# Attention, experts and second layer in one block, on eight cores

## What was changed

One block holds all three parts, so the two seams have no barrier. The semaphores of the attention part are cleared by GpSimd once twelve units of the experts are done; a semaphore `fresh` then says that layer 1's can be allocated from them. Chains of small dependent operations share one semaphore. The convolution taps (VectorE), the silu activations and the copies of the gathered tokens (ScalarE) that ended the attention block move into the first steps of the experts. Layer 1's three constant loads (`delta1`, `out1_w`, the last expert weights) and its tap setup move ahead of the seam, with their tiles at an address above those of the experts part. The length for the `If` is read early. The diff, without changes of indentation:

```diff
 def attention_block / attention_part
-        block = ctx.enter_context(nc.Block())
@@ tensor_program
             experts.pe_gather(pe, 1)
-            pe.wait_ge(mixer.gate_took, 2)
@@ scalar_program
             mixer.act_take(act, 5)
-            for j in range(3):
-                mixer.act_silu(act, j)
-            for n in range(KH):
-                experts.act_gathered(act, 0, n)
             for j in range(0, NE0, 2):
                 mixer.act_gates(act, j)
-            for j in range(3, 6):
-                mixer.act_silu(act, j)
@@ vector_program
             nc.vector.tensor_tensor(w_lo, k["w_router"][:], w_hi.bitcast(F32), ALU.subtract)
-            mixer.dve_convolve(dve, 1)
-            mixer.dve_convolve(dve, *mixer.turns[2])
-            mixer.dve_products(dve)
-            mixer.dve_convolve(dve, *mixer.turns[3])
 class Experts0
-        self.ps_ot = (banks[:, 6], banks[:, 7])
+        self.ps_ot = (banks[:, 7], banks[:, 6])
 def experts0_block / experts0_part
-        block = ctx.enter_context(nc.Block())
+    def read_longest(eng):
+        eng.wait_ge(slots.counted, 1)
+        longest[eng] = eng.value_load(k["longest"][0:1], min_val=0, max_val=T)
+    def gpsimd_program(pool):
+        pool.wait_ge(experts.d_made, 12)
+        pool.wait_ge(experts.relued, 12)
+        pool.wait_ge(experts.g_made, 12)
@@ sync_program
             experts.sp(sp, 0, range(experts.RAW, experts.NS))
+        at_end["early"](sp)
@@ tensor_program
             for s in range(experts.STEPS):
+            if s == 2:
+                pe.wait_ge(mixer_in.gate_took, 2)
                 experts.pe_step(pe, 0, s)
+            if s == 1:
+                pe.wait_ge(mixer_in.gate_took, 2)
...
                     pe.wait_ge(experts.ot_taken, NL)
+                pe.wait_ge(mixer_in.silued, len(mixer_in.convs))
+                pe.wait_ge(mixer_in.cps, 1)
...
+            if s == NU - 4:
+                pe.wait_ge(k["fresh"], 1)
@@ scalar_program
-                if s == 0:
-                    for n in range(KH, 2 * KH):
+        for n in range(2 * KH):
                         experts.act_gathered(act, 0, n)
+        for s in range(experts.STEPS):
                 experts.act_step(act, 0, s)
+            if s == 0:
+                mixer_in.act_silu(act, 0)
+            if s == 1:
+                mixer_in.act_silu(act, 1)
+                read_longest(act)
+            if s == 2:
+                for j in range(2, 4):
+                    mixer_in.act_silu(act, j)
+            if s == 3:
+                for j in range(4, 6):
+                    mixer_in.act_silu(act, j)
@@ vector_program
+        mixer_in.dve_convolve(dve, 1)
             for s in range(experts.STEPS):
                 experts.dve_step(dve, 0, s)
+            if s == 0:
+                mixer_in.dve_convolve(dve, *mixer_in.turns[2])
+            if s == 1:
+                mixer_in.dve_convolve(dve, *mixer_in.turns[3])
+                mixer_in.dve_products(dve)
+                read_longest(dve)
...
+        at_end["dve"](dve)
             mixer.dve_sum(dve)
             take_sum(dve, 0)
+        dve.wait_ge(summed, 1)
 def layer1_block / layer1_part
-        block = ctx.enter_context(nc.Block())
@@ sync_program
-            sp.dma_start(scan.delta[:], io["delta1"]).then_inc(scan.delta_loaded, 16)
-            end.sp(sp)
-            experts.sp(sp, range(experts.AHEAD, experts.NS))
+    def early_loads(sp):
+        sp.dma_start(scan.delta[:], io["delta1"]).then_inc(scan.delta_loaded, 16)
+        end.sp(sp)
+        experts.sp(sp, range(experts.AHEAD, experts.NS))
+    def early_dve(dve):
+        mixer.dve_setup(dve)
@@ gpsimd_program
-            nc.gpsimd.memset(experts.g[:, :, FP1:], 0.0).then_inc(experts.g_clear, 1)
             scan.pool_start(pool)
+        pool.wait_ge(xn_made, 1)
+        nc.gpsimd.memset(experts.g[:, :, FP1:], 0.0).then_inc(experts.g_clear, 1)
@@ tensor_program
             keep_warm(nc, banks[:, 2], k["ones"], 6)
-            pe.wait_ge(norm.taken, TT)
+        pe.wait_ge(norm.counted, TT)
@@ vector_program
-            mixer.dve_setup(dve)
             norm.dve_1(dve)
 def program
+        block = whole.enter_context(nc.Block())
+        @block.gpsimd
+        def _(pool):
+            attention["gpsimd"](pool)
+            moe["gpsimd"](pool)
+            nc.clear_and_free_semaphores(used_first)
+            nc.gpsimd.memset(mark[:], 0.0).then_inc(fresh, 1)
+            layer1.update(layer1_part(nc, sb1, semaphores("l1", kept)[0], io, banks, k, out, stored))
+            def early_loads(sp):
+                sp.wait_ge(fresh, 1)
+                layer1["early"](sp)
+            def early_dve(dve):
+                dve.wait_ge(fresh, 1)
+                layer1["dve"](dve)
+            early.update({"early": early_loads, "dve": early_dve})
+            layer1["gpsimd"](pool)
+        @block.tensor
+        def _(pe):
+            attention["tensor"](pe)
+            moe["tensor"](pe)
+            layer1["tensor"](pe)
...
+    nc.clear_and_free_semaphores(kept)
+    nc.all_engine_barrier()
```

More of the change, by code:

```diff
@@ L44 @@
 BLOCKS = SLOTS // P
+HIGH = 86016
 UV0, W0 = 2 * KH * FS0, 2 * KH * FS0 + JS0 * H
@@ L139, with __init__ @@
 class Router:
-    def __init__(self, nc, sb, sem, name, ps, x_t, own, gw, lower, w, X_, TOP, renorm):
+    def __init__(self, nc, sb, sem, chain, name, ps, x_t, own, gw, lower, w, X_, TOP, renorm):
         self.nc, self.ps, self.x_t, self.own, self.gw, self.lower, self.w, self.X_, self.TOP, self.renorm = (
@@ L149, in __init__ @@
         self.gt, self.eq = (sb(name + s, [P, self.tt, X_, X_]) for s in ("_gt", "_eq"))
-        self.logits, self.shifted, self.exped, self.weighed, self.equal, self.before = (
-            sem(f"{name}_{s}") for s in ("logits", "shifted", "exped", "weighed", "equal", "before"))
-        self.chain = Chain(sem(name + "_chain"))
+        self.logits, self.shifted, self.exped, self.weighed = (sem(f"{name}_{s}") for s in ("logits", "shifted", "exped", "weighed"))
+        self.chain = chain
     def pe(self, pe):
@@ L205, with __init__ @@
 class Slots:
-    def __init__(self, nc, sb, sem, ps, router, flag, before, ones, numbers, place, onehot, longest):
+    def __init__(self, nc, sb, sem, chain, ps, router, flag, before, ones, numbers, place, onehot, longest):
         self.nc, self.ps, self.router, self.flag, self.before, self.ones, self.numbers, self.place, self.onehot, self.longest = (
@@ L215, in __init__ @@
         self.ready, self.masked, self.summed, self.placed, self.counted = (sem("sl_" + s) for s in ("ready", "masked", "summed", "placed", "counted"))
-        self.chain = Chain(sem("sl_chain"))
+        self.chain = chain
     def dve_setup(self, dve):
@@ new lines, in attention_part @@
+    ident, eps = k["ident"], k["eps"][:, 0:1]
+    x_res, t_hi, t_lo = (k[s] for s in ("x_res", "t_hi", "t_lo"))
+    xn, hn, h_tok, t_tok = (sb(s, [P, TT, H]) for s in ("xn", "hn", "h_tok", "t_tok"))
+    hn_t, xn_t, t_t = (sb(s, [P, KH, T]) for s in ("hn_t", "xn_t", "t_t"))
+    k_t, v_tok = k["kv"][:, 0:KT * T].rearrange("p (m t) -> p m t", m=KT), k["kv"][:, KT * T:].rearrange("p (t n) -> p t n", t=TT)
+    ident_bf, mask_bf = sb("ident_bf", [P, P], BF16), sb("mask_bf", [P, T + P], BF16)
+    RW = KH * NKV * D
@@ new lines, in attention_part @@
+    in_raw = k["in_raw"][:, 0:KH * PROJ0].rearrange("p (k n) -> p k n", k=KH)
+    order = [("wk", 0), ("wq_tiles", 0), ("wv", 0), ("wq_tiles", 1), ("wo_tiles", 0), ("wq_tiles", 2), ("wo_tiles", 1), ("wq_tiles", 3), ("wo_tiles", 2), ("wo_tiles", 3)]
+    NW = len(order)
+    weights = sb("weights", [P, NW, RW])
+    weights_of = lambda name, g: order.index((name, g))
+    chunk = lambda name, g, n: weights[:, weights_of(name, g)].rearrange("p (a n) -> p a n", n=n)
+    wk, wv = chunk("wk", 0, NKV * D), chunk("wv", 0, NKV * D)
@@ new lines, in attention_part @@
+    wq = lambda u: chunk("wq_tiles", u // UNITS, KH * P)[:, u % UNITS]
+    wo = lambda u: chunk("wo_tiles", u // UNITS, H)[:, u % UNITS]
+    dram_of = lambda name, g: (io[name].rearrange("(k p) n -> p k n", p=P) if name in ("wk", "wv") else
+                               io[name][g * UNITS:(g + 1) * UNITS].rearrange("u p n -> p u n"))
+    ld = [sem(f"ld{i}") for i in range(NW)]
+    (ld_x, ld_small, ld_in0, constants, xn_made, hn_made, x_turned, hn_turned, xn_taken, hn_taken,
+     k_made, k_took, v_made, v_took, h_made, t_made, t_turned, t_taken, t_his, t_los, added, spread) = (sem(s) for s in (
+        "ld_x", "ld_small", "ld_in0", "constants", "xn_made", "hn_made", "x_turned", "hn_turned", "xn_taken", "hn_taken",
+        "k_made", "k_took", "v_made", "v_took", "h_made", "t_made", "t_turned", "t_taken",
+        "t_his", "t_los", "added", "spread"))
@@ new lines, in attention_part @@
+    first_eps, eps_set = sb("first_eps", [P, 1]), sem("eps_set")
+    chain = k["chain"]
+    norm_x = Norm(nc, sb, sem, chain, "nx", x_res, first_eps[:, 0:1], True)
```

(271 more changed lines are left out.)

998 lines of the change are left out of this document (363 added, 635 removed).

## The program it belongs to

```python
x = L0_attn_x
xn = layernorm(x)
x = x + mixer0(xn) + attention_and_moe0(xn)   # mixer: in_proj, 4-tap conv, silu, chunked scan, gate, norm, out_proj
xn = layernorm(x)
x = x + mixer1(xn) + moe1(xn)
```

```python
h = x + attention(rmsnorm(x, ln1_w), wq, wk, wv, wo)
return h + moe(rmsnorm(h, ln2_w), gate_w, w1, w2, w3)      # relu(t @ w1) * (t @ w3) @ w2, top 2 of 8
```

## The kernel as it stood

| | us |
|---|---|
| median of three runs | 314.81 |
| profiled execution, its own time | 314.67 |
| span of its slowest core | 312.5 |
| TensorE (PE) busy | 279.1 (89%) |
| VectorE (DVE) busy | 135.6 (43%) |
| ScalarE (ACT) busy | 132.5 (42%) |
| expert matmuls of layer 0, up product (PE, line 1030) | 47.6 |

### Its profile

One profiled execution on the slowest core, in us unless ns is written; L12 is line 12 of the kernel. 1 busy time (PEld: TensorE's weight loads), 2 busy tenths in 40 slices (PEclk: granted clock), 3 DMA queues, 4 the chain that ended last, 5 costly groups with the idle time before them and its releaser, 6 DMA issues. The chain is left out here.

```text
span 312.5 us, 5531 instructions; the slowest of 8 cores (311.0 to 312.5 us)
## 1 busy us (share of the span) xinstructions
PE 279.1 (89%) x2098; PEld 177.4 (57%) x2098; DVE 135.6 (43%) x365; ACT 132.5 (42%) x359; POOL 3.4 (1%) x14
## 2 busy tenths in 40 slices
PE   8898999999979970999999999999737897999993
PEld 8755767767757860354343354344527674647683
DVE  1325555654643796122611831331304488870231
ACT  1546566567555845322233231121400876532240
POOL 0000000000000000000000000000002000000000
PEclk9999999999999997799999999999895999999999
DMA  6999998000000031126898995957795641000000
GB/s 157 289 309 298 342 338 299 4 0 3 0 0 3 0 110 69 67 101 222 284 282 274 316 302 157 331 195 263 219 329 164 210 104 37 1 1 2 2 0 17
DMA packets 13654, 47.68 MB, mean 153 GB/s; under 512 B 1320, under 2 KB 6712, under 8 KB 12344
## 3 DMA queue, kind: packets, MB, share of 16 engines
q1 hardware_dynamic: 13192, 45.99, 45.8%
q10 hardware_dynamic: 432, 1.29, 1.6%
HBM read 47.11 MB, written 0.17 MB: 151 GB/s over the span
## 5 line engine op out<-in xcount | busy, mean ns | idle before, releaser
L1030 PE MATMUL banks<-t_raw,t_kv 128*32 128x512 f32 x384 | 47.6, 615 | 8.2 <-PEq L2142 8.2
L1121 DVE TENSOR_TENSOR t_x_g<-t_x_r,banks 128x256 f32<-128x256 f32 x24 | 10.1, 420 | 59.8 <-ACT t_x_r L1096 59.8
L1096 ACT ACTIVATE t_x_r<-banks 128x256 f32<-128x256 f32 x24 | 9.2, 384 | 58.8 <-PE banks L1030 58.8
L87 PE MATMUL banks<-t_ones 128*128 128x128 f32 x136 | 21.9, 332 | 9.5 <-PEq L2142 7.5
L1030 PEld LDWEIGHTS banks<-t_raw,t_kv 128*32 128x32 f32 x384 | 11.3, 111 | 28.5 <-issue 26.6
L87 PEld LDWEIGHTS banks<-t_ones 128*128 128x128 f32 x136 | 21.0, 245 | 10.1 <-issue 7.6
L561 ACT ACTIVATE t_probs<-banks,t_nb 128x256 f32<-128x256 f32 (+1 forms) x64 | 26.0, 425 | 0.0
L1056 PE MATMUL banks<-t_raw,t_x_g_t 128*32 128x256 f32 x384 | 25.5, 385 | 0.0
L495 PE MATMUL banks<-t_hn_t,t_weights 128*128 128x256 f32 x64 | 16.6, 381 | 1.2 <-DVE t_pt_b L598 1.2
L503 PE MATMUL banks<-t_weights,t_o 128*128 128x256 f32 x64 | 16.6, 381 | 0.0
L575 ACT ACTIVATE t_o<-banks 128x256 f32<-128x256 f32 x16 | 6.2, 385 | 24.4 <-PE banks L547 24.4
(11 more groups left out here) (308 smaller groups left out, 493.2 us busy)
## 6 DMA issues: line engine op xcount, KB each, us to landing
t_raw<-in_x_w SPq DMA_DIRECT2D x32, 768.0 KB, 8.4
t_raw<-in_x_w SPq DMA_DIRECT2D x7, 1088.0 KB, 7.2
t_weights<-in_wq_tiles SPq DMA_DIRECT2D x4, 512.0 KB, 12.3
t_weights<-in_wo_tiles SPq DMA_DIRECT2D x4, 512.0 KB, 11.2
t_in_raw<-in_in_w SPq DMA_DIRECT2D x1, 1344.0 KB, 7.0
t_in_raw<-in_in_w SPq DMA_DIRECT2D x1, 1160.0 KB, 12.6
t_x_raw<-in_x_w SPq DMA_DIRECT2D x1, 1088.0 KB, 11.5
t_s_delta<-in_delta SPq DMA_DIRECT2D x1, 1024.0 KB, 6.8
```

The costliest lines, as they stand in the source:

```text
L87: nc.tensor.matmul(bank[:, 0:P], ones, ones, start=True, stop=True)
L1030: mm = self.nc.tensor.matmul(self.ps_uv[u % 2][rows, :], self.buf["x"][:, c, first:first + Q1], self.raw(s)[:, c * 2 * FS0:(c + 1) * 2 * FS0],
L1096: self.nc.scalar.activation(self.buf["r"][:, u % 2], self.ps_uv[u % 2][:, 0:FS0], ACT.Relu).then_inc(self.relued, 1)
L1121: self.nc.vector.tensor_tensor(self.buf["g"][:, u % 2], self.buf["r"][:, u % 2], self.ps_uv[u % 2][:, FS0:2 * FS0], ALU.mult).then_inc(sel ...
```

## A guess before measuring

The prediction took TensorE to bound the kernel where the change acts. It summed 9.9 us at the first seam and 8.2 at the second to 18.1 us off 314.8, so about 297 us, range 292.5 to 302.

## Timing with the edit

New time over old: 0.960, so faster.

The changed kernel takes 302.2 us (median of four runs) against 315.05 us of the kernel before: ratio 0.960, 95% interval 0.957 to 0.963. That is 12.85 us less; 18 us were forecast, and 302.2 lies just outside the range. The profiled execution took 302.03 us, with a span of 300.2 us on its slowest core. Two slow runs, one of the kernel before (338.72 us) and one of the kernel without its `If`s (337.0 us), are left out of the ratios.

A forecast was written before the change was run, and what follows sets the result against it.

The forecast's parts named there:

- First seam: Last gather matmul to first expert matmul: TensorE's pause and cold clock go, 8.2 + 1.7 = 9.9 us saved.
- 8.2 us of pause: From the last gather matmul's end at 116.29 to the first expert matmul at 124.45; expected to vanish.
- 1.7 us of cold clock in the first step: The first expert step's 16 matmuls took 3.64 us against 1.92 late in the stage; without the pause they run warm.
- VectorE and ScalarE had room for the taps: First four expert steps: taps and activations spread there fit, so the first expert matmul can follow the gather directly.
- Second seam: Experts to layer 1: without barrier and clear, warming matmuls become the limit and layer 1's transposes start 8.2 us earlier.
- the jump over the skipped body of the `If`: A jump over the skipped branch, like a short stall in the first steps, would give back some gain; no size given.
- The price of a warming matmul: Second seam: 24 took 3.86 us, 0.161 each; these and layer 1's 30 end at 225.08 + 54 x 0.161 = 233.8.
- The semaphore clear: During the experts: waits for twelve units and should be over long before step 28 asks for it.
- The loads that moved amid the experts: Layer 1's three constant loads, formerly issued behind the seam, go out amid the experts; the DMA engines have room.
- The strongest counter-case: Expert weights transfer-bound: same end despite earlier start; 2.6 MB of constants cost 8 us, eating the second gain; near 323 us.

## Review

### Why the prediction was right about the first seam and wrong about the second

The main cause of the gain is that the taps, the activations and the copies of gathered tokens no longer stand between the last gather matmul and the first expert matmul. With them put back in their old order, in one block and without a barrier, the kernel took 309.44 us instead of 302.2; the kernel before took 315.05. So spreading that work is worth 7.2 us (6.6 by the ratios to the kernel before, 0.981 and 0.960), and the missing barriers with all else that the merge does are worth the other 6 (309.44 against 315.59 us for the kernel before, measured beside it).

- **First seam: 9.9 us forecast, 10.5 measured.** The forecast had 8.2 us of pause and 1.7 us of cold clock in the first step. Both terms came out: the first expert matmul now starts 0.27 us after the last gather matmul starts instead of 8.50, the first step's 16 matmuls take 1.92 us instead of 3.64, and the clock, which had gone from 1.00 to 0.50 in the pause, stays at 1.00. The 10.5 us are those of the whole stage of the experts, from the last gather matmul to the first warming matmul. That VectorE and ScalarE had room for the taps beside the first steps held as well: VectorE was busy for 4 us on end and TensorE never waited. Of the pause 3.3 us came with the barrier (8.50 us with it, 5.19 in the old order without it): 1.5 us from ScalarE's last activation to TensorE's restart, and the rest because the barrier made TensorE wait for that activation, which its first matmuls do not need.

- **Second seam: 8.2 us forecast, 2.75 measured. This is the step that failed.** The second seam is where the experts end and layer 1 begins; small matmuls whose results nobody uses, here called warming matmuls, keep TensorE busy over it, 24 ahead of the seam and 30 behind it. The prediction took the stretch from the residual sum to layer 1, 10.4 us in the kernel before, for barrier and semaphore clear, and let layer 1's warming matmuls follow the first ones without a pause. It named the jump over the skipped body of the `If`, but as something that might give a little back, with no price. That jump is most of the pause (without the `If`s TensorE stopped for 1.40 us in the kernel before, instead of 7.48), and the change leaves it where it was: TensorE still stops for 5.00 us. Without the `If`s the changed kernel took 295.16 us, 7 us less, and the kernel before 308.15, 7.2 us less. The merge of the blocks is worth the same with or without them, 13.0 and 12.85 us.

- **How the price of the jump comes about.** With the two bodies of TensorE and ScalarE cut to a few instructions and the `If`s kept, the pause was gone (294.67 us, one run). With the bodies whole and layer 1's weights held back, so that the DMA engines were all but idle, TensorE's pause was 1.25 us instead of 5.00 (one run; 1.04 to 1.82 against 3.33 to 5.21 us on the eight cores). In the changed kernel and in this run alike, TensorE restarts 1.4 to 1.6 us after the end of a 16 KB packet of instructions, on every core; that packet starts 5.39 us after the first warming matmul in the changed kernel and 1.67 us after it with the weights held, on the slowest cores. So the engine fetches code from beyond the body, and that fetch stands behind weights that keep the DMA engines 0.95 to 1.05 busy. The Trainium skill says, under "Runtime: NRT & Kernel Launch", section "Instruction fetch mechanics", that a taken branch whose target is not in the window already fetched forces a DMA fetch of the target page before execution goes on. The traces agree, by that packet and by the pause of 1.25 us with the DMA engines nearly idle and of 5.00 us with them full. The pause costs twice: the clock falls to 0.50 behind it, and the 30 warming matmuls take 6.46 us, where they took 3.62 after the short pause.

- **The other terms.** The price of a warming matmul, 0.161 us, was read from a group that ran partly cold; warm ones took 0.118 (2.84 us for 24). In the kernel without the `If`s the 54 took 7.55 us on the slowest core, 0.14 each (6.19 us on four of the eight), and layer 1's transposes came 7.4 us after the first of them, where the forecast had 8.7: with nothing between the two groups the sum with 0.161 errs to the slow side, so this term did not make the miss. The semaphore clear was over at 169 us, as forecast long before it was needed; the step that asks for it is step 20 of 0 to 27, and not 28. The loads that moved amid the experts cost nothing that shows: TensorE does not wait for expert weights in either trace. The strongest counter-case, expert weights bound by their transfers, did not come about: the stage began earlier and ended 9.6 us earlier by the profiles (215.49 against 225.08). Its price of 323 us was also added up doubtfully: if the 8 us of transfers are what eats the second gain of 8.2 us, that case ends near 315.

- **Sum.** 10.5 and 2.75 us less at the seams, and a start of the first seam that is 0.9 us later on the core profiled, make the 12.3 us by which the span is shorter. The forecast's miss of 5 us is, within these differences, the 5.4 us that the second seam did not give.

### What to carry to other kernels

A pause at a block's end is not all barrier: look at a seam of the same kernel with little else in it (here 1.5 us from ScalarE's last activation to TensorE's restart, with the DMA engines nearly idle) before the whole of another one is put down to it. Where an `If` with a long body lies ahead of a critical stretch, price the jump over it, and price it with the DMA load of that moment; here short bodies took the price away and a moment without transfers took most of it, but holding the transfers back shifted the collision to the next small transfer (302.52 us in all, no gain). Work that only a later stage needs is worth spreading over steps whose engines have room, even if it delays nothing but one matmul: TensorE's clock is part of the price (here 1.7 us in the first step).

### What the runs showed of the hardware that I had not expected

- The same skipped branch cost TensorE 1.04 to 1.82 us with the DMA engines nearly idle and 3.33 to 5.21 us with them full. On the slowest core ScalarE lost 2.07 us by its own branch with the DMA engines full and nothing that shows with them idle; VectorE lost 0.63 us either way.
- TensorE restarted 1.41 to 1.55 us after the end of the 16 KB packet of instructions that it had waited for, on all eight cores of both of these runs. So the length of the pause was set by when the packet came.
- A 32 KB store to memory landed in 2.0 us with the weights already in, and in 17.5 us with loads of 1088 KB ahead of it.
